# Five written engine orders of a kernel's front, made anew from measured step lengths

### What does this kernel compute?

```
# decoder layer (L0), 16 heads of 16
x = x + self_attention(layernorm(x), mask) @ w_ao + b_ao
x = x + cross_attention(layernorm(x), ctx, mask) @ w_co + b_co
x = x + gelu(layernorm(x) @ w1 + b1) @ w2 + b2
# resampler layer (L1): x are the latents; keys and values from ctx and x
a = attention(x @ q_w, concat(ctx, x)) @ out_w + out_b + x
x = x + gelu(rmsnorm(a) @ mlp_w1 + mlp_b1) @ mlp_w2 + mlp_b2
# then L2 (two wide cross attentions, MLP) and L3 (recurrent), untouched
```

### What was edited?

All five texts are replaced; each holds the same steps as before. No function, tile or wait is altered, but the counts that waits use follow from the texts. The places that matter here, cut out of the texts:

```diff
 TENSOR_ORDER = """
-xt0:0 kk0:0 ct:0 qq0:0 vv0:0 ss0:0 kk1:0 ct:1 xt0:1 kk0:1 qq0:1 xt0:2 vv0:1 kk0:2 ss0:1 ct:2 kk1:1 qq0:2 tp00:0 tp01:0
+xt0:0 ct:0 kk0:0 qq0:0 ct:1 ss0:0 kk1:0 xt0:1 vv0:0 xt0:2 kk0:1 qq0:1 ct:2 ss0:1 vv0:1 kk0:2 qq0:2 vv0:2 tp02:0 tp01:0
...
-ta0:1 qq1:0 yy0:1 ss1:0 tp00:2 tp01:2 xt1:1 at00:2 qq1:1 tp02:2 tp03:2 ss1:1 at01:2 vv1:2 tp10:0 ta0:2 tp11:0 tp12:0
-yy0:2 at10:0 tp13:0 at11:0 tp10:1 tp11:1 ta1:0 yy1:0 xt1:2 at10:1 tp12:1 qq1:2 tp13:1 ct:3 ss1:2 xt2:0 at11:1 up0:0
+ta0:1 qq1:0 yy0:1 ss1:0 tp01:2 tp00:2 xt1:1 tp02:2 tp03:2 qq1:1 at00:2 at01:2 ss1:1 tp11:0 ta0:2 tp10:0 vv1:2 tp12:0
+tp13:0 yy0:2 at10:0 at11:0 tp10:1 ta1:0 tp11:1 tp12:1 tp13:1 at10:1 xt1:2 yy1:0 qq1:2 ct:3 ss1:2 xt2:0 at11:1 up2:0
...
 VECTOR_ORDER = """
...
-mk13:0 no00:2 sh1:0 pt03:2 sj10:0 sj11:0 mk10:1 no01:2 mk11:1 mk12:1 pt11:0 mk13:1 sh1:1 re0:2 no10:0 sj10:1 pt13:0
+sh1:0 pt03:2 sj10:0 no00:2 sj11:0 mk10:1 mk12:1 mk11:1 no01:2 mk13:1 pt11:0 sh1:1 pt13:0 sj10:1 re0:2 sj11:1 no10:0
...
-No1:f Re:f La:f Lb:f wv:0 wt:0 ws:0 Yo:d wn:0 Yo:f
+Yo:e Sh10:f Pt01:f Re:d La:d Pt11:f Lb:d Pt13:f No0:f No1:f Re:f La:f Lb:f Yo:d wt:0 wv:0 ws:0 wn:0 Yo:f
...
 SYNC_ORDER = """
-go:0 lc:3 lx:3 lc:4 lx:4 lx:5 lc:5 lm:3 lm:4 lc:6 lm:5 lc:7 st:0 lx:6 st:1 lx:7 lc:8 st:2 lx:8 lm:6 lc:9 lm:7 lm:8
-st:3 lx:9 lc:a st:4 lx:a lm:9 lc:b st:5 lx:b lc:c lm:a lm:b lm:c lm:d lm:e st:6 lx:c st:8 lm:f lc:d lc:e st:7 nx:0
-lx:d lx:e lc:f st:9 lx:f st:b st:a st:c st:e wc:0 wx:0 st:d st:f
+go:0 lc:3 lx:3 lm:3 lm:4 lc:4 lx:4 lm:5 lc:5 st:0 lc:6 lx:5 lc:7 lx:6 st:1 st:2 st:3 lx:7 lm:6 lx:8 lm:7 lm:8 lc:8 lm:9
+st:4 lc:9 lc:a lc:b lx:9 lx:a st:5 lm:a lx:b lm:b lc:c lc:d st:6 st:8 lc:e lm:c lx:c lm:d lm:e lc:f st:7 lx:d lx:e st:9
+lx:f st:b st:a lm:f wc:0 st:c st:e nx:0 wx:0 st:d st:f
```

More of the change, by code:

```diff
@@ L150 @@
 TENSOR_ORDER = """
-xt0:0 kk0:0 ct:0 qq0:0 vv0:0 ss0:0 kk1:0 ct:1 xt0:1 kk0:1 qq0:1 xt0:2 vv0:1 kk0:2 ss0:1 ct:2 kk1:1 qq0:2 tp00:0 tp01:0
-tp02:0 tp03:0 vv0:2 at00:0 at01:0 vv1:0 ss0:2 ta0:0 kk1:2 yy0:0 tp00:1 tp01:1 tp02:1 tp03:1 at00:1 at01:1 xt1:0 vv1:1
-ta0:1 qq1:0 yy0:1 ss1:0 tp00:2 tp01:2 xt1:1 at00:2 qq1:1 tp02:2 tp03:2 ss1:1 at01:2 vv1:2 tp10:0 ta0:2 tp11:0 tp12:0
-yy0:2 at10:0 tp13:0 at11:0 tp10:1 tp11:1 ta1:0 yy1:0 xt1:2 at10:1 tp12:1 qq1:2 tp13:1 ct:3 ss1:2 xt2:0 at11:1 up0:0
-up1:0 up2:0 up3:0 dn0:0 dn1:0 ta1:1 dn2:0 ct:4 dn3:0 xt0:3 tp10:2 yy1:1 kk0:3 qq0:3 tp11:2 tp12:2 tp13:2 at10:2 xt2:1
@@ L156 @@
[L156 to L175, removed]
@@ L176 @@
-Up0:e Tp03:d Up1:e Up2:e Dn0:e Ss0:f Dn1:e Dn2:e Up3:e Tp10:d Tp11:d Tp12:d Dn3:e Tp13:d At0:d Ss1:f At1:d Tp00:f
-Tp01:f Tp02:f Ta:d Tp03:f Yy:d At0:f Tp10:f Tp11:f Tp12:f Tp13:f At1:f Xt:d Ta:f Up0:d Yy:f Up1:d Dn0:d Up2:d Xt:f
-Dn1:d Dn2:d Up3:d Up0:f Dn3:d Up1:f Dn0:f Dn1:f Up2:f Up3:f Dn2:f Dn3:f
+xt0:0 ct:0 kk0:0 qq0:0 ct:1 ss0:0 kk1:0 xt0:1 vv0:0 xt0:2 kk0:1 qq0:1 ct:2 ss0:1 vv0:1 kk0:2 qq0:2 vv0:2 tp02:0 tp01:0
+tp03:0 kk1:1 tp00:0 at01:0 ss0:2 at00:0 vv1:0 ta0:0 kk1:2 yy0:0 tp01:1 tp02:1 tp00:1 tp03:1 at00:1 at01:1 xt1:0 vv1:1
@@ new lines @@
+ta0:1 qq1:0 yy0:1 ss1:0 tp01:2 tp00:2 xt1:1 tp02:2 tp03:2 qq1:1 at00:2 at01:2 ss1:1 tp11:0 ta0:2 tp10:0 vv1:2 tp12:0
+tp13:0 yy0:2 at10:0 at11:0 tp10:1 ta1:0 tp11:1 tp12:1 tp13:1 at10:1 xt1:2 yy1:0 qq1:2 ct:3 ss1:2 xt2:0 at11:1 up2:0
+up1:0 up0:0 up3:0 ta1:1 dn0:0 dn1:0 ct:4 dn2:0 dn3:0 xt0:3 tp11:2 tp12:2 tp13:2 yy1:1 kk0:3 tp10:2 qq0:3 at10:2 xt2:1
+at11:2 ss0:3 kk1:3 up0:1 up3:1 up2:1 ta1:2 up1:1 dn0:1 xt0:4 tp00:3 dn1:1 dn2:1 dn3:1 qq0:4 yy1:2 tp01:3 tp02:3 ct:5
+vv0:3 tp03:3 kk0:4 xt2:2 at01:3 ss0:4 at00:3 up2:2 up0:2 up3:2 up1:2 dn0:2 dn1:2 kk1:4 ta0:3 dn2:2 xt0:5 dn3:2 kk0:5
@@ new lines @@
+qq0:5 yy0:3 ss0:5 vv1:3 kk1:5 tp03:4 tp00:4 xt1:3 tp01:4 tp02:4 vv0:4 qq1:3 ss1:3 at01:4 vv0:5 tp03:5 at00:4 tp02:5
+tp00:5 ta0:4 vv1:4 at01:5 tp01:5 yy0:4 tp10:3 tp11:3 at00:5 vv1:5 ta0:5 tp12:3 tp13:3 at10:3 at11:3 xt1:4 yy0:5 ta1:3
+qq1:4 yy1:3 xt1:5 ss1:4 ct:6 qq1:5 xt2:3 up0:3 up1:3 up3:3 up2:3 dn0:3 ss1:5 xt0:6 dn1:3 dn2:3 qq0:6 tp13:4 tp12:4
+tp11:4 tp10:4 at11:4 dn3:3 at10:4 vv0:6 ta1:4 kk0:6 tp11:5 yy1:4 tp10:5 ct:7 at10:5 ss0:6 xt2:4 up2:4 up0:4 up3:4 up1:4
+dn0:4 tp12:5 xt0:7 tp13:5 kk1:6 dn1:4 dn2:4 at11:5 tp00:6 tp01:6 tp02:6 tp03:6 ta1:5 dn3:4 at01:6 at00:6 yy1:5 kk0:7
@@ new lines @@
+ta0:6 qq0:7 Lt:8 yy0:6 xt2:5 ss0:7 vv1:6 up0:5 up2:5 up1:5 up3:5 xt1:6 dn0:5 dn1:5 qq1:6 tp00:7 tp03:7 tp02:7 tp01:7
+kk1:7 ss1:6 dn2:5 dn3:5 Ct:8 vv0:7 Kk:8 Vv1:8 at01:7 Qq:8 tp11:6 tp10:6 at00:7 Ss0:8 vv1:7 tp13:6 tp12:6 at10:6 ta0:7
+Ss1:8 at11:6 yy0:7 Tp01:8 ta1:6 Vv0:8 Tp00:8 xt1:7 yy1:6 Ct:9 qq1:7 Lt:9 Tp02:8 Tp03:8 Vv1:9 ss1:7 Qq:9 xt2:6 At0:8
+up3:6 up2:6 up0:6 up1:6 dn0:6 Tp13:8 Tp10:8 Tp11:8 Tp12:8 dn1:6 dn2:6 dn3:6 At1:8 Kk:9 Ta:8 tp11:7 tp12:7 tp10:7 Yy:8
+Lt:b Ss0:9 Ct:b at10:7 tp13:7 Vv1:b at11:7 Xt:8 Vv0:9 Up0:8 Up3:8 ta1:7 Up2:8 Up1:8 Vv0:b Lt:a Ss1:9 Dn0:8 Dn1:8 Dn2:8
@@ new lines @@
+Dn3:8 Tp03:9 Tp01:9 Ct:a yy1:7 Tp00:9 Kk:b Tp02:9 xt2:7 Qq:b up1:7 up3:7 up2:7 up0:7 Vv1:a Ss0:b dn0:7 dn1:7 Tp13:9
+Tp11:9 Tp10:9 At0:9 Tp12:9 dn2:7 At1:9 Ss1:b dn3:7 Tp01:b Tp02:b Tp00:b Ta:9 Qq:a Tp03:b Ct:c Kk:a Vv0:a Tp10:b Lt:c
+Yy:9 Ss0:a At0:b Vv1:c Xt:9 Tp12:b Tp13:b Tp11:b Up0:9 Up2:9 At1:b Up3:9 Up1:9 Vv0:c Ta:b Ss1:a Dn0:9 Dn1:9 Dn2:9 Tp02:a
+Dn3:9 Lt:e Tp00:a Tp03:a Yy:b Tp01:a Tp10:a Kk:c Ct:e Tp11:a Qq:c At0:a Ss0:c Xt:b Vv1:e Tp12:a Up1:b Tp13:a Up2:b Up0:b
+Vv0:e At1:a Up3:b Ta:a Dn0:b Lt:d Ss1:c Dn1:b Dn2:b Dn3:b Tp00:c Ct:d Tp01:c Yy:a Kk:e Vv1:d Tp02:c Tp03:c Qq:e At0:c
@@ new lines @@
+Vv0:d Ss0:e Qq:d Xt:a Tp11:c Tp13:c Tp12:c Tp10:c Up3:a Up0:a Up2:a Up1:a At1:c Ss1:e Ta:c Dn0:a Dn1:a Dn2:a Dn3:a
+Tp01:e Tp03:e Tp02:e Kk:d Tp00:e Yy:c Lt:f Tp12:e Tp13:e Ct:f Tp11:e Tp10:e At0:e Ss0:d At1:e Vv1:f Ss1:d Xt:c Vv0:f
+Ta:e Up0:c Yy:e Up3:c Qq:f Up2:c Up1:c Kk:f Dn0:c Dn1:c Tp02:d Tp00:d Dn2:c Xt:e Tp01:d Dn3:c Up2:e Up0:e Up1:e Tp03:d
+Ss0:f Dn0:e Up3:e Tp11:d Dn1:e Tp13:d Tp10:d Tp12:d Dn2:e Ss1:f At0:d At1:d Tp03:f Dn3:e Tp02:f Ta:d Tp00:f Tp01:f Yy:d
+Tp13:f Tp12:f Tp11:f Tp10:f At0:f Xt:d At1:f Up0:d Ta:f Up2:d Yy:f Up1:d Dn0:d Dn1:d Xt:f Dn2:d Up3:d Up0:f Dn3:d Up1:f
@@ L179 @@
+Dn0:f Dn1:f Up2:f Up3:f Dn2:f Dn3:f
 """
 VECTOR_ORDER = """
-la0:0 lb0:0 la0:1 la0:2 lb0:1 ke0:0 lb0:2 ce:0 mk00:0 mk01:0 mk02:0 ke1:0 ce:1 mk03:0 sh0:0 ke0:1 sj00:0 sj01:0 ke0:2
-mk00:1 ce:2 mk01:1 mk02:1 ke1:1 mk03:1 sh0:1 pt01:0 sj00:1 pt03:0 no00:0 sj01:1 no01:0 mk00:2 mk01:2 mk02:2 mk03:2
-ke1:2 re0:0 pt01:1 la1:0 no00:1 pt03:1 lb1:0 sh0:2 no01:1 sj00:2 sj01:2 re0:1 la1:1 mk10:0 mk11:0 lb1:1 pt01:2 mk12:0
-mk13:0 no00:2 sh1:0 pt03:2 sj10:0 sj11:0 mk10:1 no01:2 mk11:1 mk12:1 pt11:0 mk13:1 sh1:1 re0:2 no10:0 sj10:1 pt13:0
@@ L186 @@
[L186 to L205, removed]
@@ L206 @@
-Mk12:d Re:e Mk13:d La:e Sh10:d Lb:e Sh11:d Yo:c Pt01:d Ke:f Pt03:d Mk00:f Mk01:f Mk02:f Mk03:f Sh00:f Sh01:f Pt11:d
-Yo:e Pt13:d No0:d Mk10:f Mk11:f Mk12:f No1:d Mk13:f Pt01:f Sh10:f Pt03:f Re:d Sh11:f La:d Pt11:f Pt13:f Lb:d No0:f
-No1:f Re:f La:f Lb:f wv:0 wt:0 ws:0 Yo:d wn:0 Yo:f
+la0:0 lb0:0 la0:1 la0:2 lb0:1 ce:0 lb0:2 ke0:0 ce:1 mk00:0 mk01:0 mk02:0 mk03:0 ke1:0 sh0:0 ke0:1 sj00:0 mk00:1 mk02:1
+mk01:1 mk03:1 sj01:0 ke0:2 sh0:1 pt03:0 ce:2 pt01:0 ke1:1 sj00:1 no01:0 no00:0 sj01:1 mk02:2 mk01:2 mk03:2 mk00:2 ke1:2
@@ new lines @@
+re0:0 pt01:1 la1:0 pt03:1 no00:1 lb1:0 no01:1 sh0:2 sj00:2 sj01:2 re0:1 mk10:0 mk11:0 mk12:0 la1:1 mk13:0 pt01:2 lb1:1
+sh1:0 pt03:2 sj10:0 no00:2 sj11:0 mk10:1 mk12:1 mk11:1 no01:2 mk13:1 pt11:0 sh1:1 pt13:0 sj10:1 re0:2 sj11:1 no10:0
+no11:0 la1:2 pt11:1 lb1:2 pt13:1 re1:0 la2:0 ce:3 lb2:0 no10:1 mk12:2 mk10:2 mk11:2 no11:1 mk13:2 sh1:2 sj10:2 la0:3
+sj11:2 ce:4 lb0:3 yo:0 pt13:2 pt11:2 re1:1 la2:1 ke0:3 lb2:1 no10:2 la0:4 mk02:3 mk00:3 lb0:4 mk03:3 mk01:3 no11:2 sh0:3
+sj00:3 sj01:3 ke1:3 yo:1 re1:2 la2:2 pt01:3 ce:5 pt03:3 lb2:2 ke0:4 mk02:4 mk01:4 mk00:4 mk03:4 no00:3 la0:5 sh0:4
@@ new lines @@
+no01:3 lb0:5 sj00:4 ke1:4 yo:2 sj01:4 ke0:5 re0:3 la1:3 mk02:5 mk01:5 mk00:5 mk03:5 lb1:3 sh0:5 pt03:4 sj00:5 pt01:4
+sj01:5 ke1:5 mk13:3 mk11:3 no01:4 mk12:3 pt03:5 mk10:3 no00:4 sh1:3 sj10:3 pt01:5 re0:4 no01:5 sj11:3 no00:5 pt11:3
+la1:4 pt13:3 lb1:4 no11:3 no10:3 re0:5 la1:5 lb1:5 re1:3 la2:3 mk12:4 ce:6 lb2:3 mk11:4 mk10:4 mk13:4 la0:6 sh1:4 lb0:6
+sj10:4 sj11:4 mk11:5 mk12:5 mk10:5 mk13:5 sh1:5 pt13:4 pt11:4 sj10:5 yo:3 no11:4 no10:4 sj11:5 ke0:6 pt11:5 re1:4 la2:4
+ce:7 lb2:4 mk03:6 mk02:6 mk01:6 mk00:6 no10:5 la0:7 sh0:6 lb0:7 pt13:5 sj00:6 sj01:6 no11:5 ke1:6 pt01:6 pt03:6 yo:4
@@ new lines @@
+no00:6 no01:6 re1:5 la2:5 lb2:5 ke0:7 mb:8 re0:6 mk00:7 mk02:7 mk03:7 mk01:7 la1:6 lb1:6 sh0:7 sj00:7 sj01:7 pt01:7
+pt03:7 ke1:7 mk10:6 mk11:6 mk12:6 mk13:6 yo:5 Ce:8 sh1:6 Ke:8 sj10:6 sj11:6 no01:7 pt11:6 Mk02:8 Mk03:8 no00:7 Mk00:8
+pt13:6 Mk01:8 no10:6 Sh00:8 Mk11:8 no11:6 re0:7 la1:7 Mk10:8 lb1:7 Sh01:8 Mk13:8 Ce:9 Mk12:8 Pt01:8 re1:6 Pt03:8 la2:6
+lb2:6 mk13:7 mk12:7 mk11:7 Sh10:8 No0:8 mk10:7 Sh11:8 sh1:7 Pt13:8 sj10:7 mb:9 mb:a Pt11:8 sj11:7 yo:6 No1:8 Ke:9 pt11:7
```

(21 more changed lines are left out.)

31 lines of the change are left out of this document (21 added, 10 removed).

### Where does the old version spend its time?

How to read it: one execution, slowest core, us unless ns; L and a number is a source line. 1 busy time by engine, 2 the same in 40 slices (tenths; PEclk the granted TensorE clock), 3 DMA queues, 4 the chain that set the end, 5 groups by cost and what they waited for, 6 DMA issues and landing times. The chain is left out here.

```text
span 2162.4 us, 47850 instructions
## 1 busy us (share of the span) xinstructions
PE 2031.2 (94%) x19010; PEld 1698.0 (79%) x19010; DVE 1409.9 (65%) x2966; ACT 932.1 (43%) x2620; POOL 819.6 (38%) x1235
## 2 busy tenths in 40 slices
...
## 3 DMA queue, kind: packets, MB, share of 16 engines
...
## 5 line engine op out<-in xcount | busy, mean ns | idle before, releaser
L2088 PE MATMUL l2a_ps_y<-l_wo,l2a_oT 128*128 128x256 f32 x1024 | 242.3, 379 | 2.4 <-ACT l2a_oT L1695 2.4
L2088 PEld LDWEIGHTS l2a_ps_y<-l_wo,l2a_oT 128*128 128x128 f32 x1024 | 189.4, 190 | 25.7 <-ACT l2a_oT L1695 2.7
L1724 ACT ACTIVATE l2a_exps<-l2a_ps_s,l2a_shift 128x65 f32<-128x65 f32 x512 | 156.4, 327 | 0.8 <-DVE l2a_shift L1787 0.8
L1695 ACT ACTIVATE l2a_oT<-l2a_ps_o 128x512 f32<-128x512 f32 x128 | 69.5, 595 | 189.0 <-PE l2a_ps_o L2073 189.0
L1719 ACT ACTIVATE l2a_fifth_v<-l2a_ps_r 128x256 f32<-128x256 f32 x64 | 24.6, 384 | 266.8 <-PE l2a_ps_r L1976 266.8
L1724 ACT ACTIVATION_READ_ACCUMULATOR l2a_exps<-l2a_ps_s,l2a_shift 128x1 f32 x512 | 112.1, 219 | 0.0
L1834 DVE TENSOR_TENSOR l2a_v<-l2a_ps_r,l2a_second_sum_v 128x256 f32<-128x256 f32 x64 | 27.2, 424 | 119.8 <-POOL l2a_second_sum_v L1539 119.8
L2671 DVE TENSOR_TENSOR_SCAN shared<-t_wT,shared 128x256 f32<-128x256 f32 x128 | 102.8, 867 | 0.3
L1976 PE MATMUL l2a_ps_o<-late,shared 128*128 128x256 f32 x384 | 95.2, 384 | 2.3 <-DVE l2a_h_half L1862 1.8
L1976 PE MATMUL l2a_ps_r<-shared,late 128*128 128x256 f32 x384 | 95.3, 384 | 0.7 <-DVE l2a_second_sum_v L1828 0.7
L1793 DVE TENSOR_TENSOR l2a_probs<-l2a_exps,l2a_inv_sum 128x256 f32<-128x256 f32 x128 | 92.4, 722 | 4.4
...
## 6 DMA issues: line engine op xcount, KB each, us to landing
...
shared<-in_l_wv SPq DMA_DIRECT2D x1, 2048.0 KB, 16.1
...
shared<-in_l_wq SPq DMA_DIRECT2D x1, 2048.0 KB, 7.9
```

The source lines that it names most:

```text
L1695: nc.scalar.activation(oT[u][:].rearrange("d e n t -> d (e n t)"), o_bank[u][:], ACT.Copy).then_inc(o_ready, 1)
L1724: last = nc.scalar.activation(exps[e][:, m, :], score_bank[e][:, m * KEYS:(m + 1) * KEYS], ACT.Exp, bias=shift[e][:, m:m + 1], scale=scale ...
L2088: nc.tensor.matmul(y_bank[r][:, u * DIM:(u + 1) * DIM], oT[u][:, r, h], wo[:, 2 * p + h, :], start=(p == 0 and h == 0 and u == 0), stop=Fa ...
```

### How fast was the old version?

| | before |
|---|---|
| time, median of 3 | 2170.06 us (2164.22 to 2171.51) |
| the profiled execution's own time | 2164.13 us |
| its span | 2162.4 us |
| TensorE busy | 2031.2 us (94%) |
| VectorE busy | 1409.9 us (65%) |
| ScalarE busy | 932.1 us (43%) |
| granted TensorE clock, mean | 0.977 |
| TensorE busy from 0 to 50 us of the span | 34.71 us |
| VectorE busy from 50 to 100 us | 45.03 us |

### What was expected?

The prediction took TensorE, busy for 94% of the span, to bound the kernel. Its terms 3 + 2 + 3 = 8 us gave 2162 us, 8 times in 10 between 2150 and 2173 us.

### Did it help?

Run time went up by 0.63%.

| | before | changed |
|---|---|---|
| median of 5 executions each | 2170.06 us (2164.22 to 2171.75) | 2183.89 us (2176.23 to 2186.55) |
| ratio to before, 95% interval | | 1.0063 (1.0048 to 1.0078) |
| the profiled execution's own time, its span | 2164.13, 2162.4 us | 2185.74, 2184.0 us |
| granted TensorE clock, mean | 0.977 | 0.970 |
| TensorE starts on the next layer | 685.62 us | 707.12 us |

The change made the kernel slower, by 13.8 us in the medians and by 21.6 us between the two profiled spans. The part behind the front is as long as it was: 2162.4 - 685.6 = 1476.8 us before, 2184.0 - 707.1 = 1476.9 us after. All of the loss lies in the front.

The account below looks back on a forecast made before the run.

Parts of the forecast that it names:

- The ramp: Up to 250 us, where three jobs start and no MLP work fills gaps: most of TensorE's waiting was placed here.
- the long wait before an attend step: The 5.85 us wait between 50 and 100 us, read as needing VectorE's copy; moving the copy earlier gains about 3 us.
- the clock: TensorE's granted clock from 50 to 150 us, read as costing about 10 us; a shorter wait recovers say 2 us.
- the rest: Gains elsewhere in the first 685 us, above all from 200 to 250 us: 2 to 3 us.
- The weight load moved to the end: Load `nx`, moved behind job e's store, issued near 640 us: lands before the next layer starts at 685.6 us; counted as nothing.
- VectorE's preparations behind the last but one job: Preparations that `Yo:d` now precedes: off the path by a few microseconds, counted as nothing.
- The step that failed: Gains outside the long wait and the clock, above all from 200 to 250 us: 2 to 3 us.
- The way to the other side: Next layer held up some 5 us, gaps eat the gain, clock falls: about 2178 us; slower by over 0.3% got 0.13.

### Why was the prediction wrong?

It was 2162 us, and the kernel took 2183.89 us, and 2178.60 us in a second measurement, against 2170.06 and 2168.78 us for the kernel before.

The main cause of the loss: from 250 us on, results of ScalarE and GpSimd steps come late for TensorE, because in the new orders steps that make one another longer (table loads between exponentials and gelus; bias additions beside normalisations) stand right ahead of what TensorE needs next, and TensorE's clock falls behind nearly all of the waits of 2 us or more. From 250 us to the end of the front TensorE waited 22.9 us instead of 11.2 us, and ran at half clock for stretches that cost 18.1 us instead of none. With ScalarE's list mended in four places the changed kernel took 2159.20 us, with the bias additions in GpSimd's list put back ahead of the inverse roots 2163.26 us, with both 2151.64 us.

Point by point:

- The ramp, the front up to 250 us. The prediction gave about 3 us for the long wait before an attend step, 2 us for the clock and 2 to 3 us for the rest, above all from 200 to 250 us. The profiled execution had 6.0 us less waiting by 250 us and 2.0 us less lost to the clock, so 8 us, the predicted sum, but that it fits is partly luck. The wait was read rightly: VectorE's copy ended at 96.43 us and the attend step started at 96.53 us. With the copy moved ahead the wait of 5.85 us vanished, but waits of 1.55 to 2.55 us on other steps took its place: from 50 to 100 us TensorE was idle for 11.5 us, where it had been 11.6 us. That term brought next to nothing. Instead 4.7 us came in the first 50 us, to which the prediction gave nothing; from 100 to 200 us 2.5 us were lost, and from 200 to 250 us 3.6 us gained. The clock's cost before was 7.7 us of busy time, not the 10 us that the prediction read from the stretches; its gain was 2.0 us in one profile and 6.3 us in the other.
- The weight load moved to the end, and VectorE's preparations behind the last but one job. They were counted as nothing, and cost nothing: the loads were issued at 659.5 us and first used at 683.5 us, and the part behind the front is 1476.8 us long before and 1476.9 us after.
- The step that failed: "Elsewhere, above all from 200 to 250 us, I count 2 to 3 us." It put the 435 us behind 250 us at no loss, and the prediction names steps of TensorE, VectorE and SyncE only, none of ScalarE and GpSimd. The runs showed a loss of 29.8 us there. On ScalarE, `Ex01:d Ge3:c Ex11:d Ge2:c` needs a table load of 1.28 us ahead of nearly every step; four places where exponentials and gelus alternate stood in front of waits of up to 4.85 us. Such switches are not new: the front had 44 table loads before and 46 after. What is new is that TensorE had no other work ready in front of the steps that waited for their results; in the old orders none of its waits behind 250 us was longer than 1.2 us. On GpSimd, bias additions of 1.3 us moved from in front of an inverse root to right behind it, beside VectorE's pair of normalising instructions, which then took up to 2.8 us instead of 0.7 us; all 32 pairs took 39.2 us instead of 25.1 us.
- The clock. It was counted once, as a gain of the ramp. As a loss it was the largest term, 16.1 us of the 21.5 us by which the first profiled front ended later, and 11.6 of 16.7 us in the second profile. With both lists mended, putting back one wait of 4.85 us took the kernel from 2151.64 to 2159.37 us, and the clock fell right behind it. Not every fall hangs on such a wait: with GpSimd's new order alone in the kernel before, the clock cost 8.3 us more and the waits only 1.8 us, and why is open.
- The way to the other side, 2178 us, had late weights and late preparations hold up the next layer, new gaps eat the gain, and the clock fall once more. The first two did not happen. New gaps and falls of the clock did, but as 11.7 us and 18.1 us behind 250 us, the main terms and not a remainder.

That the orders were made from measured step lengths did not prevent this: a measured length is true for the neighbours that the step had when it was measured. The runs show this of two costs, a table load and a normalisation beside an addition; how the lengths were put together is not known from them.

What stays open: with both lists mended the clock still fell at 635 us, for 6.8 us, with no wait of 0.9 us or more near it. Before that TensorE had run attend steps from 631.0 us on, with waits of 0.25 and 0.79 us among them. The changed kernel too has a fall there without such a wait, at 653.5 us. No run tells why. Nor does a run tell what the mended ScalarE list would bring in the kernel before, or how much of its gain is fewer table loads and how much is that gelus stand ahead of exponentials.
